# Sorting the tokens by expert in two parts, the first of them ahead of the last two attention blocks' end

## What was changed

The tokens are sorted twice. The first sort takes the first five sequences (10 tiles of tokens) and fills seven full tiles of one expert each (`AHEAD_TILES` = 10 - 3); it is spread over the last two attention blocks. Tokens of these sequences that fill no whole tile are left to the second sort, which places them and the last three sequences' tokens in the other 12 tiles. The second sort's steps are put between the first tiles' steps on each engine, in straight code for tiles 0 to 6. Tile 0's first layer stands ahead of the last `values`. The last two blocks' normalisation, now on ScalarE, and the last block's scale and shift, now on GpSimd, stand between the tiles' steps as well. Counting is done by a chain of bf16 matmuls with shifted columns, in place of additions on VectorE; floors are taken by integer operations. The work buffers of the experts move to `parts`, the selection masks to the attention mask's buffer, and all of `w1` is loaded in block 14.

```diff
-PICKS = 4
+FIRST = 5
+AHEAD_TILES = FIRST * TT - (EXPERTS - 1)
+FAR = 64.0 * P
...
+        class Sort:
+            def __init__(self, of, tiles, at, out, below, picks):
+                self.tiles, self.at, self.out, self.below, self.sel = tiles, at, out, below, picks
...
+        masks_room = bias_all[:, :, :].rearrange("p n e -> p (n e)")
+        first = Sort("first", FIRST * TT, 0, AHEAD_TILES, float(P - 1), masks_room[:, 0:FIRST * TT * P].rearrange("p (t e) -> p t e", e=P))
+        rest_of = Sort("rest", TILES, AHEAD_TILES, SORTED - AHEAD_TILES, 0.0,
+                       masks_room[:, FIRST * TT * P:(FIRST * TT + TILES) * P].rearrange("p (t e) -> p t e", e=P))
...
-        hid = words[:, 1, 0:DFF]
-        hid_t = words[:, 1, DFF:2 * DFF].rearrange("p (m t) -> p m t", m=MC)
-        sel = probs[:, :, :, :].bitcast(BF16).rearrange("p s h (b e) -> p (s h b) e", e=P)[:, 0:TILES, :]
+        parts_room = parts[:, :, :, :, :, :].rearrange("p s o r c k -> p (s o r c k)").bitcast(F32)
+        hid = parts_room[:, 0:DFF]
+        hid_t = parts_room[:, DFF:2 * DFF].rearrange("p (m t) -> p m t", m=MC)
+        xg_t, z_a, z_b, z_c = (parts_room[:, 2 * DFF + n * E:2 * DFF + (n + 1) * E] for n in range(4))
...
-                    for r in range(EXPERTS):
-                        load_w1(r, 0)
+                    for s in range(KC):
+                        for r in range(EXPERTS):
+                            load_w1(r, s)
                 if c == NB - 1:
                     sp.wait_ge(s_sc, HEADS * (NB - 1))
                     sp.dma_start(b1_sb, io["b1"].partition_broadcast(P)).then_inc(s_b1in, 16)
-                    for r in range(EXPERTS):
-                        load_w1(r, 1)
...
+            def rank(S, dst):
+                T = S.tiles
+                pe.wait_ge(s_tri, 1)
+                pe.wait_ge(S.s_oh, 1)
+                mm(dst[:, EXPERTS * TILES:EXPERTS * (TILES + T)], tri_bf[:, 1, :], S.onehot[:, :, :].rearrange("p e t -> p (e t)"), start=True, stop=True)
+                before = dst[:, 0:EXPERTS * T].rearrange("p (e t) -> p e t", e=EXPERTS)
+                mm(before, tri_bf[:, 0, :], S.onehot[:, :, :], start=True, stop=False)
+                for k in range(1, T):
+                    last = mm(before[:, :, k:T], tri_bf[:, 1, :], S.onehot[:, :, 0:T - k], start=False, stop=(k == T - 1))
+                last.then_inc(S.s_rank, 1)
+            def sum_tokens(S, dst):
+                pe.wait_ge(S.s_pick, 1)
+                pe.wait_ge(S.s_sel, 2)
+                for t in range(S.tiles):
+                    for n in range(2):
+                        last = mm(dst[:, 0:S.out], S.sel[:, t, :], S.pick[:, t, n, :], start=(t + n == 0), stop=(t + n == S.tiles))
+                last.then_inc(S.s_sum, 1)
...
+                    if c == NB - 2 and s == 9:
+                        pe.wait_ge(s_full["k"], NB)
+                        rank(first, b_six)
+                    if c == NB - 1 and s == 7:
+                        sum_tokens(first, b_six)
+                    if c == NB - 1 and s == 13:
+                        turn_x(0)
+            pe.wait_ge(first.s_eof, 1)
+            pe.wait_ge(s_wts, 16 * 2 * BATCH)
+            first_layer(0)
             values(UNITS - 1)
+            turn_x(1)
+            turn_hidden(0)
             for t in range(TT):
                 project_out(NB - 1, t)
-            flat_oh = onehot[:, :, :].rearrange("p e t -> p (e t)")
-            pe.wait_ge(s_oh, 1)
-            mm(bank[0][:, 0:EXPERTS * TILES], tri_ones[:, 0, :], flat_oh, start=True, stop=True)
-            mm(bank[0][:, EXPERTS * TILES:2 * EXPERTS * TILES], tri_ones[:, 1, :], flat_oh, start=True, stop=True).then_inc(s_rank, 1)
-            for t in range(TILES):
-            last.then_inc(s_sum, 1)
+            first_layer(1)
+            second_layer(0)
+            for j in range(1, AHEAD_TILES):
+                turn_x(j + 1)
+                turn_hidden(j)
+                if j + 1 == AHEAD_TILES:
+                    pe.wait_ge(rest_of.s_eof, 1)
+                first_layer(j + 1)
+                if j == 2:
+                    rank(rest_of, b_val)
+                if j == 4:
+                    sum_tokens(rest_of, b_val)
+                second_layer(j)
+            with pe.Fori(AHEAD_TILES, SORTED - 1) as j:
...
-                    if s == 14 and c >= 1:
+                    if s == 14 and 1 <= c < NB - 1:
                         output_apply(c - 1)
...
+                    if s == 14 and c == NB - 1:
+                        copy_x(0)
+            output_apply(NB - 2)
+            copy_x(1)
+            relu(0)
+            output_apply(NB - 1)
+            for j in range(1, AHEAD_TILES):
+                copy_x(j + 1)
+                if j == 3:
+                    act.wait_ge(rest_of.s_incol, 1)
+                    nc.scalar.activation(rest_of.pick[:, :, 1, :], rest_of.in_col[:, :, :], ACT.Identity, bias=0.0, scale=token_no[:, 1, 0:1]).then_inc(rest_of.s_pick, 1)
+                relu(j)
...
+                if c == NB - 1:
+                    experts_of_tiles(first)
+                    pool.wait_ge(first.s_incol, 1)
+                    pool.tensor_scalar(first.pick[:, :, 1, :], first.in_col[:, :, :], token_no[:, 1, 0:1], None, ALU.mult).then_inc(first.s_pick, 1)
+                    pool.wait_ge(first.s_ids, 1)
+                    pool.wait_ge(s_res, NB - 1)
+                    pool.wait_ge(s_x1st, 16 * BATCH)
+                    pool.wait_ge(s_x2st, 16 * FIRST)
+                    gather_x(0, token(0))
+                    gather_residuals(0, token(0))
...
+            gather_x(1, token(1))
...
+            offset(out_norm, NB - 1)
             gather_x(2, token(2))
-            with pool.Fori(0, (SORTED - 3) // 2) as p:
+            for j in range(1, AHEAD_TILES + 2):
+                if j + 2 == AHEAD_TILES:
+                    pool.wait_ge(rest_of.s_ids, 1)
+                    pool.wait_ge(s_x2st, 16 * BATCH)
+                gather_x(j + 2, token(j + 2))
+                inverse_root(ffn_norm, j - 1)
+                gather_residuals(j, token(j))
+                scatter_out(j - 1, token(j - 1))
+                if j == 1:
+                    scale_shift(NB - 1)
+                if j == 3:
+                    experts_of_tiles(rest_of)
+            with pool.Fori((AHEAD_TILES + 1) // 2, (SORTED - 3) // 2) as p:
...
+            def experts_of_tiles(S):
+                pool.wait_ge(S.s_starts, 1)
+                T0, T1 = S.tile_e[:, 0, :], S.tile_e[:, 1, :]
+                step(pool.tensor_scalar(T0, tile_no[:, 0:S.out], S.starts[:, 0, 1:2], None, ALU.is_ge))
+                for e in range(2, EXPERTS):
+                    step(pool.tensor_scalar(T1, tile_no[:, 0:S.out], S.starts[:, 0, e:e + 1], None, ALU.is_ge))
+                    step(pool.tensor_tensor(T0, T0, T1, ALU.add))
+                pool.tensor_copy(expert_of[:, S.at:S.at + S.out], T0).then_inc(S.s_eof, 1)
...
+            def find_experts(b0, b1):
+                ts = slice(b0 * TT, b1 * TT)
+                dve.wait_ge(s_keys, b1)
+                link(nc.vector.tensor_scalar(key[:, ts], keys[:, ts], rb_sb[:, 0:1], None, ALU.add))
+                link(nc.vector.tensor_copy(whole[:, ts], key[:, ts]))
+                link(nc.vector.tensor_tensor(above[:, ts], whole[:, ts], key[:, ts], ALU.is_gt))
+                link(nc.vector.tensor_tensor(expert_i[:, ts], whole[:, ts], above[:, ts], ALU.subtract))
+                link(nc.vector.tensor_scalar(expert_i[:, ts], expert_i[:, ts], EXPERTS - 1, None, ALU.bitwise_and))
+            def mark_experts(S):
+                T = S.tiles
+                nc.vector.tensor_tensor(S.onehot[:, :, :], expert_i[:, 0:T].unsqueeze(1).broadcast_to([P, EXPERTS, T]),
+                                        iota[:, 0:EXPERTS].unsqueeze(2).broadcast_to([P, EXPERTS, T]), ALU.is_equal).then_inc(S.s_oh, 1)
+            def bank_of(S):
+                return b_six if S is first else b_val
+            def count_tiles(S):
+                T = S.tiles
+                dve.wait_ge(S.s_rank, 1)
+                dve.wait_ge(s_edge, 1)
+                link(nc.vector.tensor_reduce(S.total[:, :], bank_of(S)[:, EXPERTS * TILES:EXPERTS * (TILES + T)].rearrange("p (e t) -> p e t", e=EXPERTS), AX.X, ALU.add))
+                nc.vector.memset(S.starts[:, 0, 0:1], 0.0)
+                link(nc.vector.tensor_tensor(S.used[:, :, :], S.total[:, :].unsqueeze(2).broadcast_to([P, EXPERTS, T]),
+                                             S.edge[:, :].unsqueeze(1).broadcast_to([P, EXPERTS, T]), ALU.is_gt))
+                if S is first:
+                    link(nc.vector.tensor_reduce(capacity[:, 0, :], S.used[:, :, :], AX.X, ALU.add))
+                    nc.vector.tensor_scalar(capacity[:, 1, :], capacity[:, 0, :], float(P), None, ALU.mult)
+                for e in range(1, EXPERTS):
```

(169 more changed lines are left out.)

235 lines of the change are left out of this document (87 added, 148 removed).

## What the kernel has to compute

```python
def forward(x, ctx):
    x = x + cross_attention(layernorm(x), ctx, ctx)         # 16 heads of 16, masks all ones
    return x + ffn_layer(layernorm(x))                      # (names shortened here)

def _L0_ffn_ref(src, ...):
    ...                                                     # self-attention, 16 heads of 16
    x = _layer_norm(src + attn, ln1_g, ln1_b)
    keys = (x @ router_w + router_b)[..., 0]
    expert_idx = jnp.remainder(jnp.floor(keys).astype(jnp.int32), N_EXPERTS)
    ff_out = jnp.zeros_like(x)
    for e in range(N_EXPERTS):
        h = jax.nn.relu(x @ W1[e] + b1[e])                  # 256 -> 1024
        y = h @ W2[e] + b2[e]                               # 1024 -> 256
        ff_out = ff_out + jnp.where((expert_idx == e)[..., None], y, 0.0)
    return _layer_norm(x + ff_out, ln2_g, ln2_b)
```

## Baseline

| | us |
|---|---|
| median of 3 runs | 634.89 (634.27 to 638.56) |
| the profiled execution | 635.66, span 633.9 |
| TensorE busy | 548.4 (87%) |
| VectorE busy | 407.9 (64%) |
| ScalarE busy | 251.1 (40%) |
| GpSimd busy | 271.8 (43%) |

### One profiled run, no edit

One profiled execution on the slowest core, in us unless ns is written; L12 is line 12 of the kernel. 1 busy time (PEld: TensorE's weight loads), 2 busy tenths in 40 slices (PEclk: granted clock), 3 DMA queues, 4 the chain that ended last, 5 costly groups with the idle time before them and its releaser, 6 DMA issues.

```text
span 633.9 us, 12580 instructions
## 1 busy us (share of the span) xinstructions
PE 548.4 (87%) x3938; PEld 372.5 (59%) x3939; DVE 407.9 (64%) x1284; ACT 251.1 (40%) x506; POOL 271.8 (43%) x338
## 2 busy tenths in 40 slices
PE   7858899999999999999999997862189999999990
PEld 4525677676676676576676664432047776666670
DVE  6364677758868867866867758756615555555562
ACT  1203555555655665665565565550011111111110
POOL 6202341532544444544444443132025666666652
PEclk8958899999999999999999999995579999999996
DMA  4555565635565665554554346370011211112110
GB/s 149 125 137 137 152 169 150 209 94 145 149 148 142 163 155 145 152 144 137 143 149 132 108 109 170 106 284 34 5 36 50 63 52 55 35 49 58 60 50 15
DMA packets 60482, 72.39 MB, mean 114 GB/s; under 512 B 9480, under 2 KB 50828, under 8 KB 60176
## 3 DMA queue, kind: packets, MB, share of 16 engines
q1 hardware_dynamic: 55760, 63.22, 35.9%
q0 software_dynamic: 3648, 8.40, 4.4%
q10 hardware_dynamic: 1024, 0.13, 0.2%
HBM read 53.90 MB, written 19.27 MB: 115 GB/s over the span
## 4 chain that ended last, share of the span: by engine, by line
PE 57%; DVE 15%; issue 9%; DMA 9%; POOL 5%; SPq 3%; ACT 1%; POOLq 0%; DVEq 0%; ACTq 0%
PE bank L696 9%; PE bank L714 8%; PE bank L425 7%; PE bank L563 7%; PE bank L431 6%; PE bank L545 5%; PE bank L525 5%; PE bank L549 3%; DVE junk_max L1087 3%; DMA q_parts<-parts 2%; DMA w<-in_x 2%; PE bank L705 2%; DMA k_parts<-parts 2%; DVE rowmax L1090 2%; SPq L315 2%
## 5 line engine op out<-in xcount | busy, mean ns | idle before, releaser
L825 ACT ACTIVATE probs<-bank 128x512 f32<-128x512 f32 x256 | 150.7, 596 | 137.6 <-PE bank L549 87.9
L1087 DVE CUSTOM_DVE_ANT_0 junk_max<-bank,bias_all 128x256 bf16<-128x256 f32 x256 | 96.0, 419 | 62.4 <-PE bank L525 61.9
L545 PE MATMUL bank<-stack 97*128 97x256 bf16 x512 | 115.3, 278 | 3.4 <-DMA stack<-rowmax_t 2.1
L1090 DVE TENSOR_REDUCE rowmax<-bank 128x2 bf16<-128x512 f32 x128 | 85.9, 685 | 47.6 <-PE bank L525 46.7
L525 PE MATMUL bank<-stack 96*128 96x256 bf16 x512 | 100.8, 281 | 10.9 <-DMA stack<-q_parts 7.3
L696 PE MATMUL bank<-w,o_t 128*128 x152 | 71.8, 616 | 0.8 <-ACT o_t L852 0.6
L425 PE MATMUL bank<-w,w_attn 128*128 128x256 f32 x256 | 70.8, 403 | 0.9 <-ACT w L742 0.5
L563 PE MATMUL bank<-probs,v_ones 128*32 128x256 f32 x1024 | 69.2, 388 | 2.0 <-ACT probs L825 2.0
L714 PE MATMUL bank<-w,stack 128*128 x304 | 68.8, 380 | 0.4 <-ACT stack L857 0.4
L872 POOL TENSOR_TENSOR rstd_output<-var_eps_output,neg_half 128x2 f32<-128x2 f32 x35 | 25.1, 717 | 102.3 <-DVE var_eps_output L1051 101.7
L852 ACT ACTIVATE o_t<-bank 128x256 f32<-128x256 f32 x19 | 7.3, 384 | 152.7 <-PE bank L688 152.7
(11 more groups left out here) (151 smaller groups left out, 781.2 us busy)
## 6 DMA issues: line engine op xcount, KB each, us to landing
w<-in_w SPq DMA_DIRECT2D x16, 512.0 KB, 8.2
k_parts<-parts SPq DMA_DIRECT2D x16, 384.0 KB, 4.2
stack<-k_parts SPq DMA_DIRECT2D x32, 192.0 KB
q_parts<-parts SPq DMA_DIRECT2D x16, 384.0 KB, 3.2
stack<-q_parts SPq DMA_DIRECT2D x32, 192.0 KB
stack<-k_parts SPq DMA_DIRECT2D x32, 128.0 KB
stack<-q_parts SPq DMA_DIRECT2D x32, 128.0 KB
w<-in_ctx SPq DMA_DIRECT2D x8, 256.0 KB, 5.8
```

Source lines behind the costliest of these rows:

```text
L545: last = mm(dst, stack_k[0:SHIFT_ROW + 1, n % 2, h, k * P:(k + 1) * P], stack_q[0:SHIFT_ROW + 1, n % 2, h, :], start=True, stop=(a == 1))
L825: nc.scalar.activation(probs[:, U % 2, i, :], b_score[i % 2][:, :], ACT.Exp).then_inc(s_exp, 1)
L1087: last = nc.vector.tensor_tensor_reduce(junk_max[:, TT * (i % 2) + t, :], b_max[i % 2][:, t * SEQ:(t + 1) * SEQ], bias_all[:, b * TT + t, ...
L1090: last = nc.vector.tensor_reduce(rowmax[:, U % 2, TT * i:TT * i + TT], b_max[i % 2][:, :].rearrange("p (t k) -> p t k", t=TT), AX.X, ALU.max)
```

## Measured

Run time went down by 3.6%.

| | before | after |
|---|---|---|
| median, runs of the first comparison | 636.72 us (634.27 to 642.79) | 614.50 us (611.60 to 617.38) |
| ratio to before, 95% interval | | 0.9637 (0.9551 to 0.9723) |
| the profiled execution | 635.66, span 633.9 | 617.38, span 615.6 |
| TensorE busy | 548.4 (87%) | 550.6 (89%) |
| VectorE busy | 407.9 (64%) | 401.9 (65%) |

The change won about 22 us. The profiled execution of the changed kernel was the slowest of its four, so the two traces lie 18.3 us apart.

A forecast was written before the change was run, and what follows sets the result against it. TensorE, gapless in the experts' stretch, and the sort's single chain ahead of it, with TensorE almost idle, were taken as the bounds. 33 us removed less 20 given back left 13 won: 621 us, range 612 to 630.

The forecast's parts named there:

- The removed time: Between last values and first tile's turn: about 31 us of the 33 us gap go, plus 2 from tile 0's first layer.
- The handover: From attention to tiles: TensorE waits about 5 us for tile 1's gather behind GpSimd's work, and loses 2 at lowered clock.
- The matmuls of the sorts: On a now full TensorE: the two sorts add some 80 small matmuls, costing 7 us.
- VectorE's share: First sort delays the last block's row maxima, 3 us; second sort's 10 us over four tiles, partly hidden, cost 3.

## Looking back

### Why the prediction was right, and which of its terms were off

The forecast was 621 us, range 612 to 630, from 33 us removed and 20 given back; measured were 614.5 us. (13 us off the 634.9 of before is 622; the forecast has 621.)

**The main cause.** Before, a single chain stood between the last attention block and the first expert tile: the last block's projection, normalisation and keys, then the sort (16.8 us), then the gather. From the end of the last values to the first tile's turn it is 32.9 us, in which TensorE was busy for 6.1 us, at a granted clock of 0.52 of 2.4 GHz (a windows row: window, length, busy us of TensorE, its weight loads, VectorE, ScalarE and GpSimd, clock, DMA share, GB/s):

```profile
427.50:460.30 32.80, 6.13 (x28) 4.23 (x28) 21.89 (x89) 0.00 (x0) 5.04 (x6) 0.52 0.06 21
```

With seven tiles' tokens sorted during the last two blocks, TensorE passes from attention to tiles, and the sorting costs only the time that it takes from engines beside other work. Three runs show it. With both sorts left out of the changed kernel it took 606.24 us, 31.8 less than the 638.01 of the kernel before beside it: that is what the new order would win if sorting were free, with the handover's remaining wait still in it. With both sorts in, the changed kernel, run again, took 613.94 us: their price is now 7.7 us, or 7.1 by the ratios to before in the two sets of runs. And the kernel before, with its one sort at the old place but in the new arithmetic, took 630.82 us: of the 24 us won over before's 637.87, the cheaper arithmetic alone gives about 7, and the other 17 come from the new order. That order holds more than the two sorts, as tile 0's first layer ahead of the last values and the last normalisation and scaling between the tiles; these moves were not tried one by one. And the 7 us are the arithmetic's worth at the old place; what it saves with the sort hidden was not measured.

**The removed time, 33 us forecast.** Right, a little low. From the last exponential to the end of tile 0's second layer the traces have 50.7 us before and 21.7 after, or 15.9 with the gather of tile 1 issued early. So 34.7 us went and 5.7 came back. The forecast began its count at the end of the last values; the 1.98 us that TensorE waited ahead of them is now filled by the first layer of tile 0 as well. As the forecast has it, the output projection takes about half of its 3.8 us at full clock (1.99), and tile 0's first layer, 5.95 us before at a granted clock of 0.50, now takes 3.7 at full clock.

**The handover, 7 us forecast.** Right in mechanism and nearly in size. The forecast named GpSimd's scale and shift of block 14 and residual of block 15 ahead of tile 1's gather, about 5 us of waiting and 2 of lowered clock. The trace has 4.42 us of idle TensorE behind a gather issued at 437.21 us, and then the granted clock at its lower level, 1.2 GHz, for some time (the third number from the end of a windows row):

```profile
427.50:440.10 12.60, 7.76 (x60) 3.17 (x52) 6.42 (x20) 4.02 (x9) 7.41 (x10) 0.95 0.17 53
440.10:446.30 6.20, 6.15 (x20) 5.23 (x21) 0.38 (x1) 1.58 (x3) 0.00 (x0) 0.55 0.00 0
446.30:500.00 53.70, 50.33 (x246) 33.78 (x245) 33.71 (x97) 9.00 (x18) 31.58 (x38) 1.00 0.18 55
```

The output projection took 3.34 us where it took 1.99 at full clock without that wait. By the Trainium skill, page "TensorE: Matmul & The Clock Gate", section "What's actually happening", the throttled clock is the default and activity releases it; this trace agrees: the clock fell while TensorE stood idle and was full again from 446.3 us, with TensorE busy since 440.1. With the gather issued ahead of GpSimd's other work the kernel took 611.48 us against 613.94, while the trace gets 5.7 us back. How long the clock stays low differs between executions: in the trace with half of the first-layer weights loaded later, which has the same wait (4.47 us), the projection took 2.08 us.

**The matmuls of the sorts, 7 us forecast for about 80.** Oversized, by more than half. The 80 matmuls (31 and 49) stand in four groups that hold TensorE for 2.7 us in all: 0.4 and 0.6 us for counting, 0.7 and 0.95 for summing the tokens. The forecast comes to 0.09 us each; the 32 with 12 columns took 0.03 us each, in a row.

**VectorE's share, 3 us in the last blocks and 3 among the tiles.** The two sorts together, matmuls and VectorE, were put at 13 us and cost 7.7 by the medians: leaving out the second gave 3.8, the first 3.9 more (2.2 by the ratios). The first sort does hold up attention. From the end of TensorE's wait for the last load of attention operands to the last exponential it was 34.6 to 35.7 us in five traces with it, 31.7 and 33.0 in two with the old order, and 29.6 without both sorts. In the changed kernel's trace VectorE's counting of tiles holds the row maxima, and so TensorE, for 1.66 us; its finding of places stands ahead of three more maxima, behind which TensorE waits only 0.38 us. The forecast has no term for the clock, which falls behind the wait of 1.66 us. The stretch in the changed kernel and the 13.6 us of it behind that wait:

```profile
395.73:431.12 35.39, 30.88 (x253) 16.16 (x253) 26.70 (x79) 17.64 (x34) 11.32 (x19) 0.78 0.55 186
413.40:427.00 13.60, 12.66 (x94) 6.51 (x98) 9.70 (x25) 6.26 (x13) 7.49 (x15) 0.62 0.46 182
```

And the stretch without both sorts:

```profile
395.64:425.27 29.63, 25.51 (x222) 13.90 (x223) 19.99 (x49) 17.33 (x35) 9.30 (x13) 0.94 0.71 237
```

TensorE is busy for 5.4 us longer with the sorts, of which the first sort's 31 matmuls are 1.1; the rest stands beside the lower clock. That does not show the clock to be the price: with half of the first-layer weights loaded later the stretch had a mean clock of 0.86 and more waiting for the row maxima (1.66 and 1.59 us), and was as long (35.4 us). So the first sort holds up attention by somewhat more than the 3 us forecast (3.7 against before, 5.8 against no sorts, in the traces), and how much of it is the clock is open. Among the tiles it is as forecast: VectorE had 0.75 us to spare in a tile, and its sort steps show as four or five waits of 0.4 to 0.9 us on TensorE, which vanish but for one without the second sort.

**What was suspected wrongly after the result.** The last exponential came 5.35 us later, and half of that seemed due to the 4 MB of first-layer weights now loaded in one burst ahead of the last attention operands. With half of them loaded later again the kernel took 614.20 us against 613.94.

**What stays open.** 33 less 20 is 13, the traces lie 18.3 apart and the medians 22 to 24. The traces add up: 34.7 us went, and 5.7 came back at the handover, 5.35 ahead of the last exponential and 5.7 among the tiles. But by the medians the handover cost 2.5 us and the two sorts 7.7, less than these traces show: 34.7 less 10.2 is 24.5, near what was measured. Single executions differ: the last exponential of five traces of the changed kernel and its near variants came at 428.4 to 434.1 us, and the profiled run of the changed kernel was its slowest. What moves it from run to run was not tried.

### What to carry to other kernels

Where a data-dependent sort or routing stands as a serial chain between two full stages, sort early what is complete and leave the remainders to a second sort beside the first consumers. It need not be free to pay: here two sorts cost 7 to 8 us and the change won 24, where a cheaper serial sort alone won 7. At the new boundary, look at what the queue that issues the first transfers does ahead of them: one gather behind 4.2 us of unrelated work cost 2.5 us by the medians and 5.7 in the trace.

### What the runs showed of the hardware

Three of VectorE's small steps of the first sort were slower than the same steps of the second, although the second's operands are wider. Timeline of the changed kernel, VectorE and GpSimd, first sort:

```profile
415.10 0.65 DVE L1361 TENSOR_TENSOR place_of_first<-place_of_first,onehot_first 128x40 f32<-128x40 f32 x1
415.79 0.22 DVE L1362 TENSOR_REDUCE row_of_first<-place_of_first 128x10 f32<-128x40 f32 x1
416.04 0.37 DVE L1363 CAST place_i_first<-row_of_first 128x10 int32<-128x10 f32 x1
416.44 0.65 DVE L1364 TENSOR_SCALAR place_i_first<-place_i_first 128x10 int32<-128x10 int32 x1
...
414.29 1.41 POOL L1002 TENSOR_TENSOR x2s<-x2s,vec 128x256 f32<-128x256 f32 x2
415.66 1.41 POOL L991 TENSOR_TENSOR resid<-src_ring,vec 128x256 f32<-128x256 f32 x2
```

And the second sort, with only transfers issued on GpSimd beside it:

```profile
473.20 0.22 DVE L1361 TENSOR_TENSOR place_of_rest<-place_of_rest,onehot_rest 128x64 f32<-128x64 f32 x1
473.45 0.26 DVE L1362 TENSOR_REDUCE row_of_rest<-place_of_rest 128x16 f32<-128x64 f32 x1
473.75 0.17 DVE L1363 CAST place_i_rest<-row_of_rest 128x16 int32<-128x16 f32 x1
473.96 0.17 DVE L1364 TENSOR_SCALAR place_i_rest<-place_i_rest 128x16 int32<-128x16 int32 x1
```

The slow ones end at 415.75, 416.41 and 417.09 us; GpSimd's tensor operations, 0.7 us each, end at about 415.7, 416.4 and 417.1. The reduction between them is not slowed. The Trainium skill, page "SBUF — State Buffer", section "Who interferes with whom", says that the port pair shared by the two engines is locked for one of them at a time: a VectorE operation with two SBUF inputs contends with a GpSimd instruction that reads SBUF, a cast or tensor-scalar can run in a mode that takes the pair and then waits for the whole of a GpSimd instruction that issued first, and a reduction never contends. The trace agrees in all four rows. That the ports are the cause is read from these ends alone; no run moved GpSimd's work away. It costs about 1.1 us of VectorE (0.43, 0.20 and 0.48) in the last block's busiest stretch. The same three durations, to 0.01 us, stand in the traces with the weights loaded later and without the second sort.

Small bf16 matmuls in a row are cheap at full clock: 32 with 12 columns each took 0.95 us in a row, 30 ns each, though the record of one is 168 ns long in the mean.

Behind a short wait of TensorE the granted clock may fall or not. In the changed kernel's last block it was 1.00 up to a wait of 1.66 us, which ended at 413.40 us, and 0.50 from 417 to 423. With half of the weights loaded later the same wait of 1.66 us had a clock of 1.00 behind it for 5 us, and the fall came only after a second wait, of 1.59 us. In the kernel before a wait of 2.08 us in this block had no fall behind it; with one sort at the old place the same wait, which ended at 418.10 us, had a clock of 0.66 behind it, from 418 to 423. How much time a fall costs is another matter, as the stretch above shows, which was 35.4 us long at a mean of 0.78 and of 0.86.
